# Order of VectorE's work around K, a diagonal in two broadcast products, another bank for the sum, and layer-norm tiles moved by a group

**Profile.** One profiled execution on the slowest core, in us unless ns is written; L12 is line 12 of the kernel. 1 busy time (PEld: TensorE's weight loads), 2 busy tenths in 40 slices (PEclk: granted clock), 3 DMA queues, 4 the chain that ended last, 5 costly groups with the idle time before them and its releaser, 6 DMA issues. The chain is left out here.

```text
span 959.4 us, 12985 instructions
## 1 busy us (share of the span) xinstructions
PE 819.8 (85%) x4760; PEld 532.7 (56%) x4760; DVE 700.2 (73%) x874; ACT 489.2 (51%) x694; POOL 597.0 (62%) x372
## 2 busy tenths in 40 slices
PE   2679989899998988999998999999797869981188
PEld 1456655556655555666564665656554547761078
DVE  4554877986777687667866986988887375699975
ACT  5333555554444645354464744443436534698650
POOL 3528887767778865778785877689697700062300
PEclk9779999999999998999999999999999979995589
DMA  7010000001100000020000002000010000000001
GB/s 265 24 54 12 23 1 23 1 23 33 34 13 12 12 12 12 12 60 8 23 6 17 12 12 77 13 12 12 12 45 1 1 1 1 0 1 0 0 23 66
DMA packets 19388, 23.17 MB, mean 24 GB/s; under 512 B 3584, under 2 KB 13952, under 8 KB 19328
## 3 DMA queue, kind: packets, MB, share of 16 engines
q1 hardware_dynamic: 19328, 22.36, 8.1%
HBM read 11.87 MB, written 2.10 MB: 15 GB/s over the span
## 5 line engine op out<-in xcount | busy, mean ns | idle before, releaser
L718 DVE TENSOR_REDUCE mx<-ring 128x2 f32<-128x1024 f32 x192 | 229.5, 1222 | 122.1 <-PE ring L443 121.6
L895 POOL TENSOR_TENSOR acc<-acc,prob 128x1024 f32<-128x1024 f32 x96 | 230.0, 2396 | 21.3 <-ACT prob L557 8.9
L557 ACT ACTIVATE prob<-ring 128x1024 f32<-128x1024 f32 x128 | 127.5, 1025 | 128.7 <-PE ring L464 127.2
L895 POOL TENSOR_TENSOR acc<-acc,xs 128x1024 f32<-128x1024 f32 x47 | 112.4, 2392 | 9.0 <-ACT xs L557 4.2
L464 PE MATMUL ring<-qh,kh 64*128 64x512 f32 x384 | 92.2, 475 | 10.4 <-DVE mx L718 5.4
L443 PE MATMUL ring<-kh,qh 64*128 64x512 f32 x384 | 80.4, 439 | 23.8 <-DVE kh L710 17.6
L879 POOL TENSOR_TENSOR kcos<-kcos,rot 128x512 f32<-128x512 f32 x32 | 42.9, 1340 | 69.0 <-DVE kh L710 69.0
L464 PEld LDWEIGHTS ring<-qh,kh 64*128 64x128 f32 x384 | 37.0, 189 | 79.6 <-issue 38.7
L876 POOL TENSOR_TENSOR rot<-rot,cs 128x512 f32<-128x512 f32 x32 | 42.6, 1331 | 59.2 <-DMA rot<-early 59.2
L464 PE MATMUL ring<-qh,kl 64*128 64x512 f32 x384 | 78.6, 403 | 0.0
L464 PE MATMUL ring<-ql,kh 64*128 64x512 f32 x384 | 78.4, 402 | 0.0
(11 more groups left out here) (251 smaller groups left out, 1989.0 us busy)
## 6 DMA issues: line engine op xcount, KB each, us to landing
rot<-early SPq DMA_DIRECT2D x128, 64.0 KB, 2.0
toks<-in_ctx SPq DMA_DIRECT2D x8, 512.0 KB, 5.0
out<-xs SPq DMA_DIRECT2D x8, 256.0 KB, 2.2
xs<-in_x SPq DMA_DIRECT2D x1, 1536.0 KB, 13.5
vals<-in_L_xattn_Wkv SPq DMA_DIRECT2D x2, 512.0 KB, 7.3
toks<-in_L_ffn_w_gate SPq DMA_DIRECT2D x1, 768.0 KB, 4.8
toks<-in_L_ffn_w_up SPq DMA_DIRECT2D x1, 768.0 KB, 6.4
cs<-in_L_ffn_w_down SPq DMA_DIRECT2D x1, 768.0 KB, 4.3
```

Of the source, the lines that this page charges most:

```text
L557: nc.scalar.activation(prob[t % NP], ring[TURN["T", n, kt] % 3][:, :], ACT.Exp).then_inc(exp_done, 1)
L718: dve.tensor_reduce(mx[:, :, qt, c], M[:, :].rearrange("p (h k) -> p h k", h=2), AX.X, ALU.max).then_inc(max_done, 1)
L895: pool.tensor_tensor(acc[:, :], acc[:, :], prob[t % NP], ALU.add).then_inc(add_done, KT - end if kt == end else 1)
```

**Old kernel.**

- median of 3 runs: 963.87 us (963.16 to 967.17)
- profiled execution: 961.17 us, span 959.4 us
- TensorE busy: 819.8 us, 85%
- VectorE busy: 700.2 us, 73%
- GpSimd busy: 597.0 us, 62%
- ScalarE busy: 489.2 us, 51%
- granted TensorE clock, mean: 0.941
- TensorE busy, 372 to 420 us: 47.23 of 48 us, clock 1.00
- TensorE busy, 325 to 372 us (a step with p == 2): 40.59 of 47 us, clock 0.93
- VectorE L659, BATCH_NORM_STATS2 of context rows: 32 of 416 ns
- VectorE L664, BATCH_NORM_AGGREGATE: 48 of 163 ns

**Task.**

```
ln = layer_norm(layernorm(x));  xn = layer_norm(ctx)
q = ln @ Wq * 64 ** -0.5
k, v = concat(rope(xn @ Wk), ln @ Wk), concat(xn @ Wv, ln @ Wv)
x = x + (softmax(q @ k.T) @ v) @ Wo          # 8 heads
x = x + ffn(layernorm(x))                    # quantised weights and activations
```

**Change tried.** With `g == 0`, the statistics come behind `turned` and `low_out`; with `p == 2`, `norm_out` comes behind `turned`. The eight scaled copies that make VectorE's half of the diagonal become two products with broadcast operands. In group 2 the bank `J0` goes to the last side job when that is a value job, in place of the first. Layer-norm job (1, 1) of the next batch moves from group 1 to group 0 of `p == 2`. On ScalarE `y_rows` comes ahead of `high_out`.

```diff
@@ phase_jobs
         elif p == 2:
-            out += [("V", b, 1, 5)] + [("LN", b + 1, 1, 0)] * more
+            out += [("V", b, 1, 5)] + [("LN", b + 1, 1, 0), ("LN", b + 1, 1, 1)] * more
@@
         elif more:
-            out += [("LN", b + 1, 1, 1), ("LN", b + 1, 0, 0), ("LN", b + 1, 0, 1)] if p == 2 else \
+            out += [("LN", b + 1, 0, 0), ("LN", b + 1, 0, 1)] if p == 2 else \
                 [("V", b + 1, 0, 1), ("V", b + 1, 0, 2)]
@@ place
-            jobs(ks, ks[0] if g and ks and (n, g) != (STEPS - 1, GROUPS - 1) else None)
+            jobs(ks, None if not g or not ks or (n, g) == (STEPS - 1, GROUPS - 1) else ks[-1] if g == 2 and ks[-1][0] == "V" else ks[0])
@@ ScalarE
+                    for b in Y_ROWS.get((n, g), ()):
+                        y_rows(b)
                     if g == 0 and n:
                         high_out(n - 1)
-                    for b in Y_ROWS.get((n, g), ()):
-                        y_rows(b)
@@ VectorE, maximum
-                        for qt in range(QT):
-                            ins = dve.tensor_scalar(down[n % 2][64:128, qt * 128 + 64 * half:][:, 0:64], ident[s, s],
-                                                    nm[s, 1, qt:qt + 1], None, ALU.mult)
+                        ins = dve.tensor_tensor(down[n % 2][64:128, :].rearrange("p (q k) -> p q k", q=QT)[:, :, s],
+                                                ident[s, s].unsqueeze(1).to_broadcast([64, QT, 64]),
+                                                nm[s, 1, :].unsqueeze(2).to_broadcast([64, QT, 64]), ALU.mult)
@@ VectorE, main loop
-                    if g == 0 and n:
+                    if g == 0 and n and p != 2:
                         norm_out(n - 1)
-                    if b + 1 < B and (p, g) in STATS_AT:
+                    if b + 1 < B and (p, g) in STATS_AT and g:
                         stats(b + 1, STATS_AT[p, g])
@@
                     for k in jobs:
                         if k[0] == "K" and k[2] < 2:
                             turned(k[1], k[2])
+                    if g == 0 and n and p == 2:
+                        norm_out(n - 1)
                     if g == 0 and n:
                         low_out(n - 1)
+                    if b + 1 < B and (p, g) in STATS_AT and not g:
+                        stats(b + 1, STATS_AT[p, g])
```

**Outcome.** Change in run time: -0.48%.

The changed kernel takes 957.64 us (median of 14 executions, 953.24 to 963.92), the kernel before 963.32 us (14 executions, 956.85 to 967.17). The ratio, which isn't simply that of the two medians (those lie 5.7 us apart), is 0.9952 with a 95% interval of 0.9932 to 0.9972: about 4.6 us of 963.3 us, 2.7 to 6.6 us. Forecast were 954 us, 10 us less. The profiled execution took 958.99 us, its span 957.0 us.

A forecast was written before the change was run, and what follows sets the result against it. TensorE was taken to bound the attention part, with gains where it stands still, mostly for VectorE. Order 6, layer-norm job 3, diagonal 2 and bank 1 made 12 us, less 2 us for collisions: 954 us, range 945 to 963.5.

The forecast's parts named there:

- The new order around K: K's high part goes ahead of statistics (p == 1) or reciprocal (p == 2) in group 0: 9 us less about 3 us.
- 1.5 us off the wait in each of six steps: TensorE's 17.6 us wait for K's high part, first group with p == 1 and p == 2: 9 us in all.
- a delay from the reciprocal, 3 us for VectorE's maxima: With p == 2 the reciprocal, now behind K, delays the next maxima: about 3 us taken off the 9 us.
- its way to a slower kernel: With p == 2, work behind K delays group 2's maxima, 3 us in three batches, lower clock: 971 us; slower 0.10.
- The diagonal, put at 2 us: Two products, 0.7 us for 3.39 us; about 2 us count at the 5.9 us weight wait near the end.
- The layer-norm job, put at 3 us: Second group with p == 2 loses a 2.86 us subtraction; scores wait less for maxima, 1 us in each of three batches.
- The bank, put at a gain of 1 us: The move of the sum's bank 0, where TensorE's sum waited 3.5 us, saves perhaps 1 us.
- less 2 us: Held back for collisions from the sum of 12 us.
- some 47 us: Step length in the attention part, with TensorE busy for 46 to 47 us of it in most steps.

**Why the prediction was wrong.**

The direction held: forecast were 10 us less, measured 4.6 us less (ratio 0.9952, interval 0.9932 to 0.9972), inside the range of 945 to 963.5 us. The size was off by half, and the sum was made of the wrong terms.

**The main cause.** The new order around K, the largest term of the forecast (6 of 12 us), gave nothing clear of the noise: alone it took 960.6 us, ratio 0.9990 with an interval of 0.9965 to 1.0015. Its stop only passed to another engine. In the whole change TensorE's wait for K's high part fell from 17.6 to 5.4 us, and its wait for ScalarE's exponential rose from 5.0 to 22.6 us. Clear gains came, each alone in the kernel before, from the diagonal (957.9 us, ratio 0.9945) and from the layer-norm job that moved (958.2 us, 0.9961). That these make up the gain of the whole isn't shown: in the profiled execution of the whole, steps 1 to 11 were 2.8 us longer than before and steps 12 to 15 4.8 us shorter.

**The step that failed: "1.5 us off the wait in each of six steps", for K's high part put ahead of statistics (p == 1) or of the reciprocal (p == 2).** The view of waits names what came last, not what would come next. In the kernel before, two things ended almost together in these steps, as TensorE, released by K, stopped again at once for 0.38 us for the second: K's high part, and a chain of reciprocal (3.35 us on VectorE), product, ScalarE's high copy, and the next exponential, which stands behind that copy in ScalarE's queue and frees a ring buffer for the scores. With K out of the way TensorE went one maximum further and stopped for that chain: 3.61 us in a step with p == 2, where it had stopped 2.21, 0.38 and 0.64 us. That the reciprocal is behind it was shown by a run of the changed kernel with a copy of 0.68 us in its place, which leaves the division out: the wait for the exponential fell from 22.6 to 7.7 us, the steps with p == 2 by 3.2 to 3.9 us, and the kernel to 944.5 us. The forecast did count a delay from the reciprocal, 3 us for VectorE's maxima, and its way to a slower kernel put still more on them; it overlooked ScalarE's queue. The scores' wait for maxima fell, from 5.4 to 2.2 us.

**The clock was left out of the sum.** After the stop of 3.61 us the granted clock was 0.72, 0.50 and 0.93 in the next three stretches of 2 us, about 1.7 us lost against full clock (0.28 + 0.50 + 0.07, times 2 us); 0.50 is the lower of its two levels, 1.2 GHz. After the three shorter stops of the kernel before in this place it stayed at 1.00. With p == 1 it fell to 0.50 in both kernels, after stops of 1.66 us before and 2.34 us after; so here the length of a single stop doesn't decide by itself: one of 1.66 us was followed by a lower clock, one of 2.21 us wasn't. The prediction had a lower clock only in its way to a slower kernel. Stretches of the kernel after, and of the kernel before (length in us; busy us of TensorE, its weight loads, VectorE, ScalarE and GpSimd, then the granted clock):

```profile
352.00:354.00 2.00, 0.00 (x0) 0.00 (x0) 1.27 (x3) 1.15 (x2) 0.00 (x0) 1.00 0.00 0
354.00:356.00 2.00, 1.55 (x10) 1.23 (x12) 1.34 (x2) 1.31 (x2) 1.53 (x1) 0.72 0.03 8
356.00:358.00 2.00, 2.00 (x12) 1.62 (x10) 1.23 (x1) 1.02 (x1) 1.86 (x2) 0.50 0.00 0
358.00:360.00 2.00, 2.00 (x16) 1.54 (x15) 1.37 (x2) 1.03 (x1) 1.86 (x2) 0.93 0.00 0
```

```profile
347.00:349.00 2.00, 1.12 (x8) 0.74 (x10) 1.90 (x2) 2.00 (x3) 1.49 (x2) 1.00 0.00 0
349.00:351.00 2.00, 1.36 (x12) 0.82 (x10) 2.00 (x3) 1.27 (x2) 2.00 (x2) 1.00 0.03 8
351.00:353.00 2.00, 2.00 (x18) 1.53 (x15) 1.61 (x2) 1.03 (x1) 1.86 (x2) 1.00 0.00 0
```

**The diagonal, put at 2 us, was mis-sized: it measured 5.3 us alone.** The two products that replace eight scaled copies were to take 0.7 us; they took 0.85 us undisturbed and mostly 2.77 us, since one of the two usually meets an addition of GpSimd. That was still less than the eight instructions before, whose time ran from 1.51 to 8.24 us. Nor did the gain come where it was looked for: with the diagonal alone the sum near the end waited 5.8 us all the same, for GpSimd in place of VectorE. In the whole that wait is 1.2 us; it fell to 1.8 us already with the order alone.

**The layer-norm job, put at 3 us, measured 3.8 us alone**, but not as 1 us in each of three batches. In the trace the steps with p == 2 gave it almost all in one, 49.7 us before and 45.5 us after, in which three subtractions of 2.6 to 2.9 us had each met a GpSimd addition; undisturbed they take 0.68 us.

**The bank, put at a gain of 1 us, gave none alone (963.3 us, ratio 0.9998) and costs in company**: without it, and with ScalarE's `y_rows` in its old place, the change took 956.3 us, ratio 0.9925, by the middle values 2.6 us less than the whole. K's job then waits for a ring buffer, 0.4 us in eleven steps, which makes the steps with p == 3 and 0 0.5 us longer; that eats up the 3.5 us of the sum's wait for K's rotated part, which did go. In two of the three steps with p == 1 GpSimd's work for K also began just ahead of VectorE's product and low copy in place of just behind: in one of them these took 1.42 and 1.80 us with the bank moved and 0.73 and 0.68 us without, and TensorE's stop for the exponential 2.34 and 1.07 us.

**ScalarE's `y_rows` ahead of the high copy had no term in the sum.** In the one step where it acts it takes 2.1 us of work from between the high copy and the exponential: TensorE's stop there is 1.18 us with it, 2.40 us in the kernel before. It was always run together with the new order, so its share of the measured time stays open.

**The terms were added up as if each stood by itself.** Alone, order, diagonal, bank and layer-norm job give 1.0, 5.3, 0.2 and 3.8 us, 10 us in sum, which is the forecast by luck, as 6, 2, 1 and 3 us were put in, less 2 us; together, with `y_rows`, they give 4.6 us. Part of that is the bank. Another part, by the traces, is overlap: the long step of 49.7 us became 45.4 to 45.8 us with the order alone, with the diagonal alone, with the layer-norm job alone and with all of them, so each run counts those 4 us for itself. How often that meeting happens in executions that were not profiled isn't known, as there is one trace of each kernel, and how the rest divides between the parts stays open within their intervals.

Two smaller slips: most steps take 42.9 us and not some 47 us, and the 971 us given for a slower kernel are 7 us more than the kernel before, where 3 us in each of three batches make 9 us.

**What to carry to other kernels.**

Before a wait is counted as a gain, look for what would end next: follow the queue of every engine that feeds the stopped one, and see what else in it hangs on a slow instruction (here a reciprocal of 3.35 us on VectorE, through a copy that stands ahead of the exponential in ScalarE's queue). That is where the stop will go. Here shortening that instruction took 13 us off the changed kernel (with the division left out), where moving work around it gave nothing clear of the noise. Price each part of a change alone and without it in company, because parts that remove the same chance meeting of two engines don't add up.

**What the runs showed of the hardware.**

Some instructions of VectorE that meet an addition of GpSimd wait for up to all of it, whatever their own size. The diagonal's instructions in the kernel before and after (minimum, median and maximum ns of one):

```profile
L728 DVE TENSOR_SCALAR down<-ident,nm x64: 239/254/2384, 60.0 to 683.1; 64x64 fp32r<-64x64 f32 x64
L728 DVE TENSOR_SCALAR wdh<-ident,nm x64: 237/254/2399, 100.2 to 732.7; 64x64 fp32r<-64x64 f32 x64
```

```profile
L727 DVE TENSOR_TENSOR down<-ident,nm x16: 419/423/2534, 60.7 to 680.6; 64x256 fp32r<-64x256 f32 x16
L727 DVE TENSOR_TENSOR wdh<-ident,nm x16: 418/1025/2547, 101.1 to 732.2; 64x256 fp32r<-64x256 f32 x16
```

GpSimd's additions take 2.39 us, and an instruction of 0.25 us became one of 2.38 us; a subtraction of two SBUF tiles, 0.68 us undisturbed, took up to 2.88 us. Eight short instructions can be caught several times: in the steps in which GpSimd also scales the feed-forward weights they took 5.65, 6.80 and 8.24 us in the kernel before (1.51 us undisturbed), and the two products there 0.85, 2.97 and 3.59 us. The Trainium skill, "SBUF — State Buffer", section "Who interferes with whom", says that the two engines share a port pair as an exclusive lock, that a VectorE instruction in a mode with two ports, which `tensor_scalar` can enter, and a GpSimd instruction fully block each other, the one issued first holding the pair to its end, and that `tensor_tensor` with both inputs in SBUF contends with GpSimd's reads. This trace agrees with that: 254 ns in the median and 2384 ns at most for the scaled copies, 423 and 2534 ns for the products, against an addition of 2.39 us. Whether the scaled copies ran in such a mode, no row here shows.

Not every instruction is held up. The maxima and the reciprocals, which read a bank of PSUM, kept their time in the kernel before, though 115 of the 192 maxima and 6 of the 15 reciprocals had additions like these beside them for at least 0.3 of that time:

```profile
L718 DVE TENSOR_REDUCE mx<-ring x192: 1208/1225/1229, 40.6 to 723.2; 128x2 f32<-128x1024 f32 x192
```

```profile
L735 DVE RECIPROCAL rinv<-J x15: 3345/3347/3350, 117.9 to 743.6; 128x512 f32<-128x512 f32 x15
```
